# Causal attention on one core: maxima over 64 queries, products in quarters of the array, and an earlier turn and split of the maxima

**Profile.** The page is one execution under the profiler, slowest core; times in us unless marked ns, Lnnn a source line. Parts: engine busy times, 40 slices in busy tenths (PEclk is TensorE's granted clock), DMA queues, the critical chain, the costliest instruction groups (busy, mean ns, idle before and its releaser), DMA issues.

```text
span 316.9 us, 10650 instructions
## 1 busy us (share of the span) xinstructions
PE 305.2 (96%) x3463; PEld 163.7 (52%) x3463; DVE 269.2 (85%) x385; ACT 249.7 (79%) x503; POOL 192.5 (61%) x369
## 2 busy tenths in 40 slices
PE   5999999999899999999999999999999999999995
PEld 5576567376374645444555445545544545445332
DVE  4989858688887999999999989999999999999314
ACT  2677874555445799999899898999999989999962
POOL 6313462445621289988856865875685685595682
PEclk9999999999999999999999999999999999999999
DMA  7910678617521634553664573464255353351122
GB/s 208 257 36 0 166 181 252 162 39 200 150 51 44 163 100 116 158 131 102 184 162 96 173 204 92 108 183 119 57 151 147 80 152 94 106 164 54 43 68 68
DMA packets 39042, 39.78 MB, mean 126 GB/s; under 512 B 6966, under 2 KB 28902, under 8 KB 39014
## 3 DMA queue, kind: packets, MB, share of 16 engines
q1 hardware_dynamic: 38870, 39.35, 46.8%
q10 hardware_dynamic: 144, 0.07, 0.1%
HBM read 20.43 MB, written 18.58 MB: 123 GB/s over the span
## 4 chain that ended last, share of the span: by engine, by line
PE 81%; DVE 5%; SPq 5%; issue 3%; DMA 3%; ACT 2%; POOL 1%; POOLq 0%; DVEq 0%
PE o_ps L1146 23%; PE bank L1100 13%; PE m_ps L1123 12%; PE m_ps L1119 6%; PE bank L1044 5%; PE m_ps L1063 4%; PE m_ps L1070 4%; SPq L331 2%; PE m_ps L1080 2%; PE o_ps L1070 2%; PE m_ps L1078 2%; PE bank L1087 2%; PE bank L1063 2%; PE bank L1170 2%; DMA QK<-scratch 1%
## 5 line engine op out<-in xcount | busy, mean ns | idle before, releaser
L754 ACT ACTIVATE PT<-bank 128x512 f32<-128x512 f32 x320 | 167.2, 602 | 12.4 <-PE bank L1100 10.7
L519 POOL TENSOR_SCALAR_AFFINE_SELECT PT<-PT 128x512 f32<-128x512 f32 x128 | 79.2, 634 | 41.2 <-ACT PT L754 41.2
L1100 PE MATMUL bank<-QK 51*128 51x384 bf16 (+3 forms) x512 | 97.2, 298 | 1.2 <-ACT PT L754 0.7
L1146 PE MATMUL o_ps<-PT,Vb 128*32 128x512 f32 (+3 forms) x1024 | 88.4, 441 | 0.2 <-issue 0.2
L866 DVE TENSOR_REDUCE rmax<-m_ps 128x2 f32<-128x1024 f32 x64 | 75.6, 1220 | 6.2 <-PE m_ps L1123 5.6
L1123 PE MATMUL m_ps<-QK 48*128 48x384 bf16 (+3 forms) x512 | 75.3, 296 | 0.0
L868 DVE TENSOR_REDUCE rmax<-m_ps 128x2 f32<-128x768 f32 x64 | 61.0, 954 | 5.2 <-PE m_ps L1123 4.7
L1100 PEld LDWEIGHTS bank<-QK 51*128 51x128 bf16 x512 | 39.4, 94 | 36.7 <-ACT PT L754 24.7
L1119 PE MATMUL m_ps<-fall,pick 64*128 64x128 bf16 (+1 forms) x640 | 56.2, 208 | 1.6 <-DVE rmax L866 0.8
L471 POOL TENSOR_TENSOR parts<-rest,parts 128x1024 bf16<-128x1024 f32 (+1 forms) x8 | 19.8, 2472 | 35.2 <-ACT parts L670 35.2
L1119 PEld LDWEIGHTS m_ps<-fall,pick 64*128 64x128 bf16 x640 | 28.3, 94 | 24.2 <-issue 9.4
(11 more groups left out here) (125 smaller groups left out, 387.6 us busy)
## 6 DMA issues: line engine op xcount, KB each, us to landing
QK<-scratch SPq DMA_DIRECT2D x64, 192.0 KB, 3.7
stage<-ropc SPq DMA_DIRECT2D x14, 256.0 KB, 2.0
scratch<-parts SPq DMA_DIRECT2D x8, 384.0 KB, 3.9
scratch<-parts SPq DMA_DIRECT2D x16, 192.0 KB, 3.8
scratch<-parts SPq DMA_DIRECT2D x24, 128.0 KB, 2.5
scratch<-parts SPq DMA_DIRECT2D x8, 256.0 KB, 3.6
FT<-stage SPq DMA_DIRECT2D x7, 256.0 KB, 3.6
SU<-rstage SPq DMA_DIRECT2D x7, 256.0 KB, 3.3
```

The costliest lines, as they stand in the source:

```text
L519: nc.gpsimd.affine_select(out=blk, in_=blk, compare_op=ALU.is_ge, fill=0.0, base=0, pattern=[[0, GH], [1, P]], channel_multiplier=-1).then ...
L754: nc.scalar.activation(dst, src, ACT.Exp, scale=SCALE).then_inc(exp_done, 1)
L1100: last = nc.tensor.matmul(at("exp", g, k)[:, col:col + S - P * j], KA[at_row:at_row + rows, g, h // 2, P * j:P * (j + 1)], QA[at_row:at_ro ...
L1146: last = nc.tensor.matmul(bank[O_BANK][32 * c:32 * c + 32, P * j:S], Vb[:, j, half, c, gl, :], PT[:, gg % 2, c, KEY_COL[j]:KEY_COL[j] + S ...
```

**Starting point.**

| what | before |
|---|---|
| time, median of 3 runs | 318.34 us (318.27 to 318.64) |
| the profiled execution: time, span | 318.96 us, 316.9 us |
| granted TensorE clock | 0.999 of full speed |
| TensorE busy | 305.2 us, 96% |
| VectorE busy | 269.2 us, 85% |
| ScalarE busy | 249.7 us, 79% |
| GpSimd busy | 192.5 us, 61% |

**Task.**

```python
xn = _layernorm(x, axis=-1)                      # x: 8 batches, 512 positions, 128 wide
Q, K, V = split(xn @ w_qkv), 16 heads of 8       # rope on Q and K
attn = jnp.einsum('bqhd,bkhd->bhqk', Q, K) * scale
attn = jax.nn.softmax(jnp.where(causal, attn, -1e9), axis=-1)
s = (attn @ V).reshape(B, S, dim) @ w_proj + b_proj
g = silu(down(silu(gate(xn)) * up(xn)))          # feed-forward, hidden 384
out = x + s * g
```

**Change tried.** The maxima are taken over blocks of 64 queries instead of 128: block m has 64 queries and 64 (m + 1) keys, and a matmul of it uses 64 rows and 64 columns of the array. The two heads of a pair that shared a row tile before, one after the other, now fill the two column halves, so that one tile of maxima holds all four heads. The mask matrix is written with one matmul a quarter instead of two a row tile. The eight blocks go in five tiles, M_HELD. The products for the exponential are also split into two column halves. The turn of the maxima takes 96 columns in six matmuls, into fp32, and now stands before piece 0 of V; GpSimd does the split after its first mask instead of its third. The shift rows of each row tile have a semaphore of their own, and they are moved as 48 runs of 64 elements a row tile, instead of 24 runs of 128. Several waits of TensorE go through wait_apart, which makes the value first and then waits in an instruction by itself. The preparation of pick and fall takes four instructions less.

```diff
 M_TILES = 5
+M_PARTS = 8
+MT_ROWS = ROW_TILES * SHIFTS * 2 * M_PARTS
+
+M_HELD = ((7,), (6, 0), (5, 1), (4, 2), (3,))
 RING = 3
 O_BANK = 7
-PREPARED = 12
+PREPARED = 8
...
-
-        pick, fall = sb("pick", [P, 2, P], bf16), sb("fall", [P, 2, HALF], bf16)
+        pick, fall = sb("pick", [P, 2, HALF], bf16), sb("fall", [P, 2, HALF], bf16)
         PT = sb("PT", [P, 2, GH, 1280])
         Vb = sb("Vb", [P, TB, 2, GH, 2, 32])
-        rmax, rmid = sb("rmax", [P, 2, ROW_TILES, 2, TB]), sb("rmid", [P, GH * TB])
-        msp, mT = sb("msp", [P, P], bf16), sb("mT", [3 * GH * TB, 2, P], bf16)
+
+        rmax, rmid = sb("rmax", [P, 2, ROW_TILES, M_PARTS]), sb("rmid", [P, ROW_TILES * M_PARTS])
+
+
+        msp, mT = sb("msp", [P, MT_ROWS + M_PARTS], bf16), sb("mT", [MT_ROWS, 2, HALF], bf16)
...
         aug_in = [sem(f"aug_in{i}") for i in range(NG)]
-        shift_in = [sem("shift_in0"), sem("shift_in1")]
+
+        shift_in = [[sem(f"shift_in{i}{r}") for r in range(ROW_TILES)] for i in range(2)]
...
@@ -202,19 +209,13 @@
 
         def max_blocks(t):
 
-            if t < 2:
-                return [(0, t, 3)]
-            if t < 4:
-                return [(0, t - 2, 2), (384, t - 2, 0)]
-            return [(0, 0, 1), (256, 1, 1)]
+            return [(sum(HALF * (n + 1) for n in M_HELD[t][:at_]), m) for at_, m in enumerate(M_HELD[t])]
 
         def diagonals(bank_, t):
 
-            if t < 2:
-                return bank_[:, 384:512].rearrange("p (n k) -> p n k", n=1)
-            if t < 4:
-                return bank_[:, 256:512].rearrange("p (n k) -> p n k", n=2)
-            return bank_.rearrange("p (n c) -> p n c", n=2)[:, :, P:2 * P]
+            first = M_HELD[t][0]
+            blocks = bank_.rearrange("p (n k) -> p n k", k=HALF)
+            return blocks[:, first:first + 1, :] if len(M_HELD[t]) == 1 else blocks[:, first:M_PARTS:M_PARTS - 1 - first, :]
...
@@ -364,8 +366,8 @@
                 wait_apart(sp, e_done, b * (TILES * NG) + TILES * (g - NG + 1), idf_in, 16)
                 for r in range(ROW_TILES):
                     first = HALF * r + SHIFT_ROW
-                    sp.dma_start(QA[first:first + SHIFTS, g % NG, :, :].rearrange("a h (i q) -> a (h i) q", q=P),
-                                 mT[24 * r:24 * r + 24, g % 2, :]).then_inc(shift_in[g % 2], 16)
+                    sp.dma_start(QA[first:first + SHIFTS, g % NG, :, :].rearrange("a h (m q) -> a (h m) q", q=HALF),
+                                 mT[MT_ROWS // 2 * r:MT_ROWS // 2 * (r + 1), g % 2, :]).then_inc(shift_in[g % 2][r], 16)
...
                 mid = rmid[:, :].rearrange("p (r m) -> p r m", r=ROW_TILES)
-                part = [msp[:, 0:3 * GH * TB].rearrange("p (r a m) -> p r a m", r=ROW_TILES, a=3)[:, :, a, :]
+                part = [msp[:, M_PARTS:].rearrange("p (r a n m) -> p r a n m", r=ROW_TILES, a=3, n=2)[:, :, a, 0, :]
...
                 for j, after in ((0, 4), (3, 8), (1, 8), (2, 10)):
 
-                    if j == 2 and exists(b, g + 2):
+                    if j == 3 and exists(b, g + 2):
                         shift_parts(b, g + 2)
...
-                wait(act, shift_in[g % 2], b * 64 + 32 * ((g - 2) // 2 + 1))
-                nc.scalar.activation(mT[:, g % 2, :], src[0:3 * GH * TB, 0:P // 2].bitcast(bf16),
+                for r in range(ROW_TILES):
+                    wait(act, shift_in[g % 2][r], b * 32 + 16 * ((g - 2) // 2 + 1))
+                nc.scalar.activation(mT[:, g % 2, :], src[0:MT_ROWS, 0:HALF],
...
-                top, src = rmax[:, g % 2, :, :, :], src or m_ps[(M_TILES * g + t) % 2]
-                if t < 4:
-                    if t < 2:
-                        last = nc.vector.tensor_reduce(top[:, :, t, 3], src[:, :, :], AX.X, ALU.max)
-                    else:
-                        nc.vector.tensor_reduce(top[:, :, t - 2, 2], src[:, :, 0:384], AX.X, ALU.max)
-                        last = nc.vector.tensor_reduce(top[:, :, t - 2, 0], src[:, :, 384:512], AX.X, ALU.max)
-                else:
-                    last = nc.vector.tensor_reduce(top[:, :, :, 1], src[:, :, :].rearrange("p r (h k) -> p r h k", h=2),
-                                                   AX.X, ALU.max)
+                top, src = rmax[:, g % 2, :, :], src or m_ps[(M_TILES * g + t) % 2]
+                for col, m in max_blocks(t):
+                    last = nc.vector.tensor_reduce(top[:, :, m], src[:, :, col:col + HALF * (m + 1)], AX.X, ALU.max)
                 last.then_inc(red_done, 1)
...
             def exp_tile(b, g, k):
                 if not exists(b, g):
                     return
-                wait_free(pe, b, "exp", g, k)
-                if k == 0:
-                    wait(pe, shift_in[g % 2], b * 64 + 32 * (g // 2 + 1))
+                wait_free(pe, b, "exp", g, k, apart=True)
+                if k < ROW_TILES:
+                    wait_apart(pe, shift_in[g % 2][k], b * 32 + 16 * (g // 2 + 1), idf_in, 16)
                 rows = ROWS + SHIFTS
                 for col, h, j in exp_blocks(k):
                     at_row = HALF * (h % 2)
-                    last = nc.tensor.matmul(at("exp", g, k)[:, col:col + S - P * j],
-                                            KA[at_row:at_row + rows, g, h // 2, P * j:P * (j + 1)],
-                                            QA[at_row:at_row + rows, g, h // 2, P * j:S],
-                                            start=True, stop=True)
+                    for f in range(2):
+                        key = P * j + HALF * f
+                        last = nc.tensor.matmul(at("exp", g, k)[HALF * f:HALF * (f + 1), col:col + S - P * j],
+                                                KA[at_row:at_row + rows, g, h // 2, key:key + HALF],
+                                                QA[at_row:at_row + rows, g, h // 2, P * j:S],
+                                                start=True, stop=True)
                 last.then_inc(e_done, 1)
 
             def max_tile(b, g, t, dst=None):
                 if not exists(b, g):
                     return
                 n = b * (M_TILES * NG) + M_TILES * g + t
-                wait(pe, red_done, n - 1 if dst is None else n)
+                wait_apart(pe, red_done, n - 1 if dst is None else n, idf_in, 16)
                 slot = g % NG
                 if t == 0:
-                    wait(pe, aug_in[slot], (b + g // NG) * 32 + 32)
+                    wait_apart(pe, aug_in[slot], (b + g // NG) * 32 + 32, idf_in, 16)
                 dst = dst or m_ps[(M_TILES * g + t) % 2]
-                for f in range(2):
-                    for r in range(ROW_TILES):
-                        rows = slice(HALF * r, HALF * (r + 1))
-                        out = diagonals(dst[:, r, :], t)[:, :, HALF * f:HALF * (f + 1)]
-                        nc.tensor.matmul(out, pick[rows, f, :], fall[rows, 0:out.shape[1], :], start=(f == 0),
-                                         stop=False, skip_group_check=True)
-                for col, h, i in max_blocks(t):
-                    for r in range(ROW_TILES):
-                        last = nc.tensor.matmul(dst[:, r, col:col + P * (i + 1)],
-                                                QA[HALF * r:HALF * r + ROWS, slot, h, P * i:P * (i + 1)],
-                                                KA[HALF * r:HALF * r + ROWS, slot, h, 0:P * (i + 1)],
+                quarters = [(r, h, slice(HALF * r, HALF * (r + 1)), slice(HALF * h, HALF * (h + 1)))
+                            for h in range(2) for r in range(ROW_TILES)]
+                for r, h, rows, half in quarters:
+                    out = diagonals(dst[half, r, :], t)
+                    nc.tensor.matmul(out, pick[rows, h, :], fall[rows, 0:out.shape[1], :], start=True,
+                                     stop=False, skip_group_check=True)
+                for col, m in max_blocks(t):
+                    for r, h, rows, half in quarters:
+                        last = nc.tensor.matmul(dst[half, r, col:col + HALF * (m + 1)],
+                                                QA[HALF * r:HALF * r + ROWS, slot, h, HALF * m:HALF * (m + 1)],
+                                                KA[HALF * r:HALF * r + ROWS, slot, h, 0:HALF * (m + 1)],
                                                 start=False, stop=True, skip_group_check=True)
                 last.then_inc(m_done, 1)
...
             def transpose_shift(b, g, dst):
                 wait(pe, msp_ready, b * NG + g + 1)
-                for c in range(2):
-                    last = nc.tensor.transpose(dst[32 * c:32 * c + 32, 0:P // 2].bitcast(bf16),
-                                               msp[:, 32 * c:32 * c + 32], idh[:, :])
+                for h in range(2):
+                    for c in range(0, MT_ROWS, 32):
+                        first = M_PARTS * (1 - h) + c
+                        last = nc.tensor.matmul(dst[c:c + 32, 0:HALF], msp[:, first:first + 32],
```

(18 more changed lines are left out.)

**Predicted.** VectorE was taken nearly to set the attention pace, coupled to TensorE by a loop that eats most of its 0.38 us saving; 0.08 us a step over 30 steps, 2.4 us, gave 316 us, range 310 to 323.

**Outcome.** Slower: a run takes 4.8% more time than it did.

| kernel | median | range | runs |
|---|---|---|---|
| before | 318.41 us | 318.27 to 318.64 | 4 |
| changed | 333.49 us | 332.64 to 334.61 | 4 |

The ratio is 1.0475, 95% interval 1.0439 to 1.0511: the change makes the kernel 15.1 us slower. The span of the profiled execution is 332.3 us, against 316.9 us.

The account below looks back on a forecast made before the run.

Parts of the forecast that it names:

- VectorE's saving: VectorE's attention reductions cover fewer elements in eight instructions instead of seven: 0.53 - 0.15, about 0.38 us saved a step.
- The loop: Attention: 1.5 us to the turn, 0.85 V, 0.95 to the reduction, about 3.1 for three tiles' reductions: 6.4 us.
- TensorE's side: Attention matmuls: half the mask columns and a tenth of the maxima's product columns saved, 32 more matmuls a group; small gain.
- The strongest way to the other side: In attention the loop binds every step at 6.45 us, 0.15 us more, kernel 323 us; slower was given 0.38.

**Why the prediction was wrong.**

The forecast was 316 us, in a range of 310 to 323, and it was 333.5 us.

**Main cause.** TensorE turns the maxima ahead of V piece 0 (the widest of the four pieces of PT times V) instead of behind it. With the turn alone put back the changed kernel took 324.4 us instead of 333.5: 9.1 of the 15.1 us. Both blocks stand between tile 2 and tile 3 of the ten tiles for the exponential. V starts 0.32 us behind tile 2's last product there, and behind V the turn finds all it needs. Ahead of V the turn waits for GpSimd's split and for a PSUM bank that ScalarE must empty of the step's first exponential, for the bank last, and V waits with it. The mean from the last product of tile 2 to the first of tile 3 is 1.67 us in the changed kernel and 1.37 us with the turn put back. These 0.30 us are more than the 0.23 us by which the steps differ (6.85 and 6.62 us). Of them 0.13 are ahead of the first block (0.45 us to the turn, instead of 0.32 to V), 0.06 are the turn with what follows it, and 0.11 are V, which takes 1.00 us to a product behind it and 0.88 to the turn. So the wait is less than half of it; the rest comes of which block follows which. Up to about 0.8 of the 9.1 us may be the clock: two of the changed kernel's four executions had a mean granted clock of 0.992 and were 1.5 us longer than the other two, at 0.998; the four of the kernel with the turn back had 0.997 or more.

**The second cause.** TensorE's waits stand in instructions of their own. In the kernel before this alone took 323.1 us instead of 318.5, 4.6 us. In the changed kernel it could be told only with TensorE's loop written out, and there the separate waits cost 1.8 us (328.9 against 327.1). So of the 15.1 us, 15.1 - 9.1 - 4.6 = 1.4 us are left if they cost what they cost in the kernel before, and 4.2 us if they cost 1.8. What is left was not separated: the 32 more matmuls a step with their loads, four more for the turn, GpSimd's earlier split, the two semaphores and shorter runs of the shift rows, and the clock.

**VectorE's saving** was forecast at 0.38 us a step: right in size. The reductions' own durations add up to 256 x 0.751 = 192.3 us, before to 64 x 1.220 + 64 x 0.954 + 64 x 0.415 + 32 x 1.204 = 204.2 us, so 11.9 us less, 0.37 us a step. It was not on the path any more: VectorE waited 39.0 us for products, where it had waited some 11.

**The loop** from the last reduction over the split, the turn, V and the third maximum tile was seen, and put at 6.4 us a step, hardly more than a step took. The step that failed is the one from there to the time: "so the loop eats most of VectorE's saving; where another wait sets the step, part of it stays". It took the step to be set by VectorE or by this loop, and let TensorE's own chain of blocks only gain, though TensorE was busy 40.00 of 40 us from 200 to 240 us before the change, and VectorE 38.36. The runs show that chain setting the step: it took 6.85 us, with VectorE waiting for products, and the turn started 0.13 us behind ScalarE's first exponential in each of 16 steps, not right behind the split. The forecast left out that the turn also waits for ScalarE's bank, and that on TensorE the changed order is longer by itself. In the kernel before, with the turn alone put forward, the loop did bind, and took 7.14 us a step and 342.2 us in all; the same sum with the old reductions, 1.5 + 0.85 + 0.95 + 3.6, gives 6.9 us.

**TensorE's side** was "a small gain" from fewer columns. No price was given to the separate waits, which stood in the diff. The four quarters of a maximum tile do run side by side, but from the first product of tile 0 to the last of tile 2 a step takes 0.79 us, before 0.53 us. The separate waits alone bring the kernel before to 0.63 us there; with TensorE's loop written out, its waits on the loads and the turn back, the changed kernel has 0.60 us and took 317.0 us. So no gain of the quarters shows in this stretch, and they are not the main cause; whether they cost something is open, since writing the loop out gained 4.6 us by itself and was not run on the kernel before.

**The strongest way to the other side** named the order of turn and V, which was the main cause, with 323 us for it; it was 10 us short. It laid the loss through the loop by VectorE, 0.15 us a step, and that loop did not bind in the changed kernel; the order took 0.23 us a step, on TensorE and by ScalarE's bank. And it had nothing for the waits apart.

**What to carry to other kernels.**

Before a block is moved forward in an in-order queue, list everything it waits for, the free buffer of its output too, and ask what the block that it passes was doing during that wait: here V's 0.9 us hid the wait for two engines, and moving the turn past it cost 9.1 us in the changed kernel and 23.6 us in the kernel before. The loop through the engines has to be drawn for each of them, not only for the busiest.

A wait moved into an instruction of its own is not free on a queue that feeds short matmuls (4.6 us, for some 16 more a step, in the kernel before, and 1.8 us with the changed kernel's loop written out), and it changes the labels of the profile: waits for a named engine turn up as "issue". A control run, here the loop written out with the waits still apart, shows how much of such a sum belongs to something else: 4.6 of 6.4 us. The control that is missing is the same edit on the kernel before.

**What the runs showed of the hardware.**

Four quarters do run side by side. Four matmuls of 512 columns in four quarters took 0.39 us together, where one (L1088 at 200.64 us) takes 0.38 us:

```profile
199.68 0.39 PE L1111 MATMUL m_ps<-QK 48*64 48x512 bf16 x4
...
200.64 0.38 PE L1088 MATMUL bank<-QK 51*64 51x512 bf16 x1
```

The Trainium skill, page TensorEngine Tiling (Array Packing), section Tiling Modes, says that tiles of the array work independently, and the trace agrees. Its section Restrictions and Gotchas says that column tiling excludes the fast weight load; here a load of 64 columns took 105 ns in a quarter and one of 128 columns 94 ns in a half, which is in line with it, but the turn's loads of 32 columns, which are column tiles too, took 94 ns, so the trace does not settle it. Either way splitting doubles the loads and makes none of them shorter.

From the first matmul of V piece 0 to the next product for the exponential it takes 1.00 us, and to the turn, which has V's tile shape, 0.88 us; from the turn to the product 0.16 to 0.17 us, in every kernel here that has the order. So of the order's 0.30 us between tile 2 and tile 3 in the changed kernel a part is no wait at all: tile 2 to the turn's or V's start 0.45 instead of 0.32 us, the turn and what follows it 0.23 instead of 0.17, V and what follows it 1.00 instead of 0.88. The same page's section Tiling Modes says that a change of mode drains the engine. By that rule V, with its long matmuls, would cost more as the last block of its mode than the short turn does; the trace agrees with the sign, and no run here shows that the drain is the reason.

The granted clock of TensorE fell once at the start of the changed kernel's attention part (stretch, then busy us of each engine, clock, DMA):

```profile
core 0: us, PE busy (x) PEld busy (x) DVE busy (x) ACT busy (x) POOL busy (x), PEclk, DMA share, GB/s
108.00:112.00 4.00, 2.97 (x52) 1.77 (x50) 3.80 (x6) 3.68 (x9) 1.44 (x6) 0.99 0.35 99
112.00:116.00 4.00, 3.91 (x56) 1.75 (x60) 1.39 (x3) 2.35 (x7) 3.99 (x4) 0.59 0.06 12
```

A mean of 0.99 in the one stretch and 0.59 in the other is (0.01 + 0.41) / 0.5 x 4 us = 3.4 us at 1.2 instead of 2.4 GHz. It fell behind a stretch in which TensorE was busy 2.97 of 4 us, and came back. At half rate that is worth 1.7 us at most. The executions agree: the two of the changed kernel with a mean granted clock of 0.992 took 334.04 and 334.61 us, the two with 0.998 took 332.64 and 332.93 us, 1.5 us apart. The written-out kernel with the waits on the loads (327.1 us) shows such a fall as well, the one with the turn put back alone (324.4 us) does not. Nor does the kernel before with the turn forward, whose TensorE was busy 2.85 of 4 us from 108 to 112 us, so these rows do not tell what made the clock fall.
